# Part of a gated top-2 sum moved to TensorE, and a shortened routing chain, in a two-layer mixture-of-experts kernel

**Profile.** The page is one execution under the profiler, slowest core; times in us unless marked ns, Lnnn a source line. Parts: engine busy times, 40 slices in busy tenths (PEclk is TensorE's granted clock), DMA queues, the critical chain, the costliest instruction groups (busy, mean ns, idle before and its releaser), DMA issues.

```text
span 213.9 us, 4226 instructions
## 1 busy us (share of the span) xinstructions
PE 171.3 (80%) x1180; PEld 144.3 (67%) x1180; DVE 120.1 (56%) x479; ACT 92.6 (43%) x256; POOL 76.6 (36%) x104
## 2 busy tenths in 40 slices
PE   6999999724989999999805998726989999989900
PEld 6766678702369999998702586703389999989800
DVE  0867979789614445454507998999413332411345
ACT  2245864439124343222400674419046655656400
POOL 7294000000577700466760000000777615554600
PEclk9999999995699999999965899755699999999965
DMA  5992000003189876773125000003378756620063
GB/s 166 358 429 88 2 0 2 0 3 100 35 254 309 270 213 188 201 244 126 52 53 180 0 3 0 0 3 98 116 223 293 229 146 174 183 82 37 37 202 107
DMA packets 16965, 27.83 MB, mean 130 GB/s; under 512 B 2472, under 2 KB 8368, under 8 KB 16432
## 3 DMA queue, kind: packets, MB, share of 16 engines
q1 hardware_dynamic: 14752, 22.77, 33.4%
q0 software_dynamic: 2048, 4.20, 6.2%
q10 hardware_dynamic: 144, 0.61, 0.8%
HBM read 23.90 MB, written 3.67 MB: 129 GB/s over the span
## 4 chain that ended last, share of the span: by engine, by line
PE 55%; DVE 21%; DMA 11%; issue 5%; POOL 3%; ACT 2%; DVEq 0%; POOLq 0%
PE bank L1037 22%; PE bank L1052 15%; DMA xblk<-tokens,slot_tok 4%; PE bank L1074 3%; DMA ysel<-answers 3%; DVE work L712 2%; DMA col<-cols 2%; DMA answers<-ysort,slot_pair 2%; PE bank L987 2%; POOL xblk L379 2%; DVE stats L548 2%; DVE ysel L792 2%; PE bank L1027 2%; PE bank L960 2%; DVE top_i L554 1%
## 5 line engine op out<-in xcount | busy, mean ns | idle before, releaser
L379 POOL DMA_INDIRECT xblk<-tokens,slot_tok x32 | 30.5, 954 | 83.5 <-DVE slot_tok L719 74.4
L1037 PE MATMUL bank<-xT,wcur 128*128 x432 | 58.0, 277 | 1.0 <-issue 1.0
L1037 PEld LDWEIGHTS bank<-xT,wcur 128*128 128x128 f32 x432 | 52.5, 192 | 2.0 <-issue 1.5
L384 POOL DMA_INDIRECT answers<-ysort,slot_pair x32 | 31.1, 971 | 35.9 <-DVE ysort L757 34.7
L523 ACT ACTIVATE hidT<-bank,b_sb 128x128 f32<-128x128 f32 x92 | 26.3, 368 | 23.3 <-PE bank L1052 15.7
L778 DVE TENSOR_TENSOR hidT<-act_in,bank 128x256 f32<-128x256 f32 x31 | 13.0, 421 | 26.8 <-PE bank L1052 21.1
L757 DVE SCALAR_TENSOR_TENSOR ysort<-bank,mine,ysort 128x128 f32 x54 | 18.8, 348 | 15.1 <-PE bank L1052 14.4
L1052 PE MATMUL bank<-w_sb,hidT 128*128 x184 | 24.1, 275 | 0.0
L477 ACT ACTIVATE act_in<-bank 128x256 f32<-128x256 f32 x31 | 11.9, 384 | 26.2 <-PE bank L1037 26.2
L1052 PEld LDWEIGHTS bank<-w_sb,hidT 128*128 128x128 f32 x184 | 22.3, 192 | 0.0
L897 PE MATMUL bank<-xnT,ident_wr 128*128 128x512 f32 (+1 forms) x20 | 14.9, 874 | 8.2 <-DVE xin L792 8.2
(11 more groups left out here) (212 smaller groups left out, 277.0 us busy)
## 6 DMA issues: line engine op xcount, KB each, us to landing
wcur<-w SPq DMA_DIRECT2D x54, 256.0 KB, 3.5
wo_sb<-wo SPq DMA_DIRECT2D x2, 1024.0 KB, 8.7
w_sb<-w SPq DMA_DIRECT2D x2, 1024.0 KB
ysel<-answers SPq DMA_DIRECT2D x8, 256.0 KB, 3.4
tokens<-xn SPq DMA_DIRECT2D x4, 256.0 KB, 2.3
col<-cols ACTq DMA_DIRECT2D x1, 600.5 KB, 4.7
xin<-x_tok SPq DMA_DIRECT2D x4, 128.0 KB, 4.6
xblk<-tokens,slot_tok POOLq DMA_INDIRECT x32, 3.7
```

Of the source, the lines that this page charges most:

```text
L379: pool.indirect_dma_start(xblk[:, j, :], None, tokens[m], bass.IndirectOffsetOnAxis(ap=slot_tok[:, j:j + 1], axis=0)).then_inc(blk_in[j], 16)
L384: pool.indirect_dma_start(answers[m], bass.IndirectOffsetOnAxis(ap=slot_pair[:, j:j + 1], axis=0), ysort[:, j, :], None).then_inc(y_out[m] ...
L1037: ins = mm(bank[2 + b % 2][:, c * P:(c + 1) * P], wcur[:, b % WSLOTS, c * P:(c + 1) * P], xT[:, bass.ds(at, 1), :], start=True, stop=True)
```

**Starting point.**

| what | value |
|---|---|
| median of three runs (lowest, highest) | 215.87 us (215.8, 216.54) |
| the profiled execution: time, span | 215.62 us, 213.9 us |
| busy: TensorE, VectorE, ScalarE, GpSimd | 80%, 56%, 43%, 36% of the span |
| store of half of `xn` to `tokens`, issue to landing, median | 2.3 us |
| TensorE's granted clock, 104-107 us, 107-113, 113-117, 117-124, 124-130 | 1.00, 0.65, 0.50, 0.86, 1.00 |
| granted clock, 196-200 us, 200-207, 207-214 | 1.00, 0.81, 0.50 |

**Task.**

```python
def L0_ffn(x, wg, w0, w1, wo):                # 1024 tokens of 128
    top_vals, top_idx = top_k(x @ wg, 2)
    top_w = softmax(top_vals)
    dense_w = sum(one_hot(top_idx, 16) * top_w[..., None], axis=-2)
    for e in range(16):
        out += dense_w[:, e] * ((silu(x @ w0[e]) * (x @ w1[e])) @ wo[e])
...
x = x + attention(ln_c(x))
t = t + L0_ffn(ln_t(t))                       # t: x as tokens
x = x + conv_block(ln_c(x))                   # depthwise 3x3, norm, relu, prune, 1x1, norm, relu, prune
t = t + L1_ffn(ln_t(t))                       # 8 experts, top 2, gelu, biases
```

**Modification.** Sums: VectorE keeps the even tile of each part. For the odd tile ScalarE makes two diagonal matrices of the gates during or behind the experts (`gate_diag`), TensorE multiplies the two answers by them and adds x by an identity, all in one PSUM bank, and ScalarE copies the bank out. Ahead of the sums TensorE runs products that nobody reads (`keep_clock`): seven of 512 columns in layer 0, in place of two that ran behind the first part's sum, and four in layer 1. In layer 0 ScalarE copies all four odd tiles before it normalises the first half.

Routing: two type conversions, one product (`pair_in`) and one conversion ahead of `slot_tok` fall away: the index comparison reads the integers, the sum over experts writes integers, the pair's number is multiplied in the sixteen `in_slot` instructions, and `slot_tok` is worked out from the bank directly, with `slot_pair` behind it. `place` moves ahead of `shift`, and its masking ahead of the scaled `gap`.

```diff
 NB0, NB1 = units_for(E0), units_for(E1)
 PARTS = [slice(t, t + 2) for t in range(0, NT, 2)]
-CLOCK_ROUTE, CLOCK_CONV = 3, 4
+CLOCK_ROUTE, CLOCK_SUM0, CLOCK_SUM1 = 3, 14, 8
 PAD = HH + 2
...
             for q, tiles in enumerate(PARTS):
                 sp.wait_ge(out_ready, q + 1)
+                sp.wait_ge(sum_copy, len(PARTS) + q + 1)
                 sp.dma_start(out[:, tiles, :], xn[:, tiles, :]).then_inc(out_done, 16)
...
                                             bass.IndirectOffsetOnAxis(ap=slot_tok[:, j:j + 1], axis=0)).then_inc(blk_in[j], 16)

+                pool.wait_ge(pairs_done, m + 1)
                 for j in range(NG):
...
                     nc.scalar.copy(attT[:, t % 2, :], bank[6 + t % 2][:, 0:P]).then_inc(att_copy, 1)

+            def gate_weights(m):
+
+                act.wait_ge(gates_made, 2 * m + 2)
+                for q in range(len(PARTS)):
+                    for k in range(TOPK):
+                        nc.scalar.activation(gate_diag[:, q, k, :], ident[:], ACT.Copy, scale=gates[:, 2 * q + 1, k:k + 1]).then_inc(diag_made, 1)
+
+            def copy_sum(m, q, dst):
+
+                act.wait_ge(sum_mm, len(PARTS) * m + q + 1)
+                nc.scalar.copy(dst[:, PARTS[q].stop - 1, 0:C], bank[(2, 3, 5, 6)[q]][:, 0:C]).then_inc(sum_copy, 1)
+
             def route(m):
...


+            gate_weights(0)
             nc.scalar.activation(warm[:, 3:4], eps_t[:, 1:2], ACT.Sqrt)
             act.wait_ge(tables_made, 1)
+            for q in range(2):
+                copy_sum(0, q, x2)
             for hf in range(2):
                 ln_std(4 + hf)
+                if hf == 0:
+                    copy_sum(0, 2, x2)
+                    copy_sum(0, 3, x2)
                 act.wait_ge(shift_done, 2 + hf)
...
                 act.wait_ge(gate_tr, hf + 1)
                 nc.scalar.copy(gateT[:, hf * 512:(hf + 1) * 512], bank[hf][0:E1, :]).then_inc(gateT_done, 1)
+            gate_weights(1)
+            for q in range(len(PARTS)):
+                copy_sum(1, q, xn)

...
                 E, nb = EXP[m], NBLK[m]
                 settle()
-                link(nc.vector.tensor_copy(idx_f[:].rearrange("p (t k) -> p t k", k=TOPK), top_i[:, :, 0:TOPK]))
                 dve.wait_ge(tables_made, 1)
                 oh = onehot[:, :, 0:E]
-                nc.vector.tensor_tensor(oh, idx_f[:].unsqueeze(2).broadcast_to([P, NG, E]), iota_e[:, 0:E].unsqueeze(1).broadcast_to([P, NG, E]),
-                                        ALU.is_equal).then_inc(onehot_done, 1)
+                nc.vector.tensor_tensor(oh.rearrange("p (t k) e -> p t k e", k=TOPK), top_i[:, :, 0:TOPK].unsqueeze(3).broadcast_to([P, NT, TOPK, E]),
+                                        iota_e[:, 0:E].unsqueeze(1).unsqueeze(1).broadcast_to([P, NT, TOPK, E]), ALU.is_equal).then_inc(onehot_done, 1)
                 dve.wait_ge(onehot_done, m + 1)
...
                 incl_, pl = incl[:, 0:E, :], place[:, :, 0:E]

-                link(nc.vector.tensor_tensor_scan(incl_.rearrange("p e g -> p (e g)"), all_ones[:, 0:NG * E], bank[4][:, 0:NG * E],
+                step(nc.vector.tensor_tensor_scan(incl_.rearrange("p e g -> p (e g)"), all_ones[:, 0:NG * E], bank[4][:, 0:NG * E],
                                                   0.0, ALU.mult, ALU.add))
                 dve.wait_ge(std_done, 4 + 3 * m)
                 dve.wait_ge(var_done, 4 + 3 * m)
                 link(nc.vector.reciprocal(rstd[:], std[:]))
+                step(nc.vector.tensor_tensor(pl, bank[3][:, 0:NG * E].rearrange("p (g e) -> p g e", e=E), incl_.rearrange("p e g -> p g e"), ALU.add))
                 nc.vector.scalar_tensor_tensor(out=shift[:], in0=mv[:, :, 0], scalar=-1.0, in1=rstd[:], op0=ALU.mult, op1=ALU.mult).then_inc(shift_done, 1)
+                settle()
+                step(nc.vector.tensor_tensor(pl, pl, oh, ALU.mult))
                 nc.vector.tensor_tensor(gap[:], gap[:], rstd[:], ALU.mult).then_inc(gap_done, 1)
-                link(nc.vector.tensor_tensor(pl, bank[3][:, 0:NG * E].rearrange("p (g e) -> p g e", e=E), incl_.rearrange("p e g -> p g e"), ALU.add))
-                link(nc.vector.tensor_tensor(pl, pl, oh, ALU.mult))
-                link(nc.vector.tensor_reduce(pos[:], pl, AX.X, ALU.add))
-                link(nc.vector.tensor_copy(pos_i[:], pos[:]))
+                settle()
+                with nc.allow_low_precision(reason="whole numbers below 2048, one nonzero term per sum"):
+                    link(nc.vector.tensor_reduce(pos_i[:], pl, AX.X, ALU.add))
+                step(nc.vector.tensor_scalar(pos_blk[:], pos_i[:], P.bit_length() - 1, None, ALU.logical_shift_right))
                 step(nc.vector.tensor_scalar(pos_slot[:], pos_i[:], P - 1, None, ALU.bitwise_and))
-                link(nc.vector.tensor_scalar(pos_blk[:], pos_i[:], P.bit_length() - 1, None, ALU.logical_shift_right))
-                link(nc.vector.tensor_tensor(in_blk[:], pos_blk[:].unsqueeze(2).broadcast_to([P, NG, NG]),
+                settle()
+                step(nc.vector.tensor_tensor(in_blk[:], pos_blk[:].unsqueeze(2).broadcast_to([P, NG, NG]),
                                              iota_j[:].unsqueeze(1).broadcast_to([P, NG, NG]), ALU.is_equal))
-                step(nc.vector.tensor_tensor(pair_in[:], in_blk[:], pair_id[:].unsqueeze(2).broadcast_to([P, NG, NG]), ALU.mult))
                 for g in range(NG):
-                    nc.vector.tensor_scalar(in_slot[:, g, :], iota_p[:], pos_slot[:, g:g + 1], None, ALU.is_equal).then_inc(in_slot_done, 1)
+                    if g == 2:
+                        dve.wait_ge(dve_step, n[0])
+                    nc.vector.tensor_scalar(in_slot[:, g, :], iota_p[:], pos_slot[:, g:g + 1], pair_id[:, g:g + 1], ALU.is_equal, ALU.mult).then_inc(in_slot_done, 1)

                 ends, u = incl_[:, :, NG - 1], slice(0, E - 1)
                 link(nc.vector.tensor_copy(end_i[:, 0:E], ends))
                 link(nc.vector.tensor_scalar(end_low[:, 0:E], end_i[:, 0:E], P - 1, None, ALU.bitwise_and))
                 dve.wait_ge(slot_mm, m + 1)
-                link(nc.vector.tensor_copy(slot_pair[:], bank[5][:, 0:NG]))
-                nc.vector.tensor_scalar(slot_tok[:], slot_pair[:], TOPK.bit_length() - 1, None, ALU.logical_shift_right).then_inc(slots_done, 1)
+                nc.vector.tensor_scalar(slot_tok[:], bank[5][:, 0:NG], 0.5, -0.25, ALU.mult, ALU.add).then_inc(slots_done, 1)
+                nc.vector.tensor_copy(slot_pair[:], bank[5][:, 0:NG]).then_inc(pairs_done, 1)

...
                 dve.wait_ge(egap_done, m + 1)
                 link(nc.vector.tensor_scalar_add(den[:], egap[:], 1.0))
-                link(nc.vector.reciprocal(gates[:, :, 0], den[:]))
-                step(nc.vector.tensor_tensor(gates[:, :, 1], gates[:, :, 0], egap[:], ALU.mult))
-                settle()
+                nc.vector.reciprocal(gates[:, :, 0], den[:]).then_inc(gates_made, 1)
+                dve.wait_ge(gates_made, 2 * m + 1)
+                nc.vector.tensor_tensor(gates[:, :, 1], gates[:, :, 0], egap[:], ALU.mult).then_inc(gates_made, 1)
+                dve.wait_ge(gates_made, 2 * m + 2)

...
             def combine(m, q, x, dst, done, between=None):

-                tiles = PARTS[q]
+                t = PARTS[q].start
                 dve.wait_ge(ysel_in[m][q], 16)
-                for k in range(TOPK):
-                    for t in range(tiles.start, tiles.stop):
-                        ins = nc.vector.scalar_tensor_tensor(out=ysel[:, t, 0, :] if k == 0 else dst[:, t, 0:C], in0=ysel[:, t, k, :], scalar=gates[:, t, k:k + 1],
-                                                             in1=x[:, t, 0:C] if k == 0 else ysel[:, t, 0, :], op0=ALU.mult, op1=ALU.add)
-                        if k == 0:
-                            step(ins)
-                    if k == 0 and between is not None:
-                        between()
-                    settle()
-                ins.then_inc(done, 1)
-
+                step(nc.vector.scalar_tensor_tensor(out=ysel[:, t, 0, :], in0=ysel[:, t, 0, :], scalar=gates[:, t, 0:1], in1=x[:, t, 0:C], op0=ALU.mult, op1=ALU.add))
+                if between is not None:
+                    between()
+                settle()
+                nc.vector.scalar_tensor_tensor(out=dst[:, t, 0:C], in0=ysel[:, t, 1, :], scalar=gates[:, t, 1:2], in1=ysel[:, t, 0, :],
+                                               op0=ALU.mult, op1=ALU.add).then_inc(done, 1)

...
                 dve.wait_ge(x2_done, q + 1)
                 for t in range(tiles.start, tiles.stop):
+                    if t % 2 == 1:
+                        dve.wait_ge(sum_copy, q + 1)
                     row_stats(t, x2[:, t, 0:C])
...
             mm, tr = nc.tensor.matmul, nc.tensor.transpose

-            def keep_clock(halves):
+            def keep_clock(halves, at=7):

                 for n in [512] * (halves // 2) + [256] * (halves % 2):
```

(35 more changed lines are left out.)

**Forecast.** No engine was taken as full; three chains of short steps bound the kernel, in both routings, at the first sum and at the end. Savings of 0.45 + 0.25 + 0.9 + 1.0 = 2.6 us gave 213.2 us, between 211.2 and 215.2 us.

**After the run.** New time over old: 0.9873, so faster.

The changed kernel takes 213.71 us in the median (213.46 to 215.35), where the kernel before took 216.20 us on the same chip; the ratio is 0.9873, with a 95% interval from 0.9825 to 0.9921, so 1.3% less, some 2.7 us; the two medians are 2.5 us apart. The profiled executions have spans of 211.7 and 213.9 us. The kernel before was traced in one of its shortest executions (215.62 us, of 215.6 to 218.3 us on record for its executions at the usual pace), so differences from that trace may come out too small.

A forecast was written before the change was run, and what follows sets the result against it.

The forecast's parts named there:

- the four terms: Savings forecast for the first routing (0.45 us), second routing (0.25), first sum (0.9) and end (1.0), together 2.6 us.
- The routing term: Both routings: VectorE's chain about 1.2 us shorter, but the gather also waits for stored tokens; 0.45 and 0.25 us counted.
- The first sum: Layer 0's sum: statistics close earlier, four odd-tile copies precede normalisation, which starts near 117.3 instead of 118.23 us; 0.9 us.
- The end: Last layer's sum: last load lands near 209.4 us, last store goes near 210.5 instead of 211.5 us; 1.0 us.
- The way in which it could have turned: First sum to taps: sums too sparse, clock at 0.5 through most taps, adding about 4 us, for 217.3 us; slower 0.07.
- a possible extra for the transposes: Transposes on the fuller clock: might run faster and save more than the 2.6 us; no size given.

**Why the prediction was right, and where its steps were not.**

The change was forecast to save 2.6 us of 215.87, for 213.2 us (213.27, exactly); it came to 213.71 us, a ratio of 0.9873 (0.9825 to 0.9921). Direction and size were right. Main cause: three stretches of short steps became shorter. By the two traces the stage of the first gated sum, from the load of the answers to the next index search, fell from 30.91 to 30.22 us; the stretch from the last load to the end fell from 9.96 to 9.56 us; and the two routings fell by 0.34 and 0.42 us up to the first gather. That is 1.85 us of the 2.2 us by which the profiled spans differ; another 0.31 us lies ahead of the first routing (45.27 us, where seven other kernels with the same code there show 44.96 to 45.16), and is not the change's. The larger part of the 1.3% is the sums': with the sums moved and the routing of before the kernel took 0.9913 (0.9882 to 0.9943) of the time before, with the new routing and all sums on VectorE 0.9972 (0.9933 to 1.0011), which by itself is no clear gain. The median moved by a little more than the pair of traces shows; the interval, 1.7 to 3.8 us, holds both. The agreement of the total is in part luck: the four terms, 2.6 us together, came out as 1.85 us in the stages that they name, and each of them had a step that was wrong.

**The routing term, 0.45 and 0.25 us, came out as 0.34 and 0.42 us: the sum was right, the reason wrong.** The prediction said that VectorE's chain to the slot numbers would be 1.2 us shorter, and that the store of the normalised tokens would then hold the gather back. Two things were mistaken. First, the chain was shortened by 0.33 and 0.41 us only. The product that went into the sixteen comparisons was priced at nothing, without a reason; each comparison took 308 ns instead of 247, and together 3.65 us instead of 2.69, so that a saving of 0.42 us was bought for 0.96 us. With a second operation on a constant in place of the second per-partition operand a comparison took 246 ns, so the operand is what costs. Second, the store did not bind. With the product put back as one instruction of its own, both gathers started earlier still, by 0.50 and 0.42 us, with the store where it was, and the kernel took 0.983 (0.9781 to 0.9878) of the time before. The prediction compared the store's landing (about 53.5 us) with the end of the slot numbers (54.2 us); but the gather starts 0.8 to 0.9 us after the slot numbers end, and it should have compared the landing with the gather's own start (55.1 us), which leaves some 1.5 us and not 0.7. With the product put back, the second gather started 0.3 us behind the store's landing and at most 0.09 us later than the slot numbers alone would let it. What a price of zero overstated, a bound that was not there took back: that the sum came out was luck.

**The first sum, 0.9 us forecast, was 0.69 us.** The mechanism is the one named: ScalarE copies all four odd tiles before it normalises the first half, and the chain of the changed kernel runs over the third part's landing, the products of two parts and the last copy, to a normalisation at 117.03 us (117.3 forecast). As its first load was issued earlier, at 110.03 us against 110.60 before, the stretch from there counts: 7.00 us, where it was 7.63 before and 6.7 by the forecast. The forecast put one part's products and a copy, 1 us, behind the last landing; that load landed as foreseen, 5.8 us after the first issue, at 115.9 us, but TensorE was at the third part's products until 116.16 us, 0.3 us more. With the sums put back on VectorE and two unread products behind the first part's sum, as before, this stage was 30.88 us, so the moved sums, with the unread products ahead of them, are its cause.

**The end, 1.0 us forecast, was 0.40 us.** This term was mis-sized: that is by the pair of traces, and 0.4 to 0.7 us over all the traces (9.37 to 9.56 us with moved sums and unread products, 9.96 to 10.11 us with the sums on VectorE). The prediction let the last load land 4.0 us after its issue and put the last store 1.1 us behind the landing, after one part's three products and a copy. In the changed kernel's trace the last load, issued at 203.6 us, landed after 4.4 us, at 208.0 us; TensorE ended the third part's products at 208.14 us and the fourth's at 209.03 us, ScalarE the copy at 209.32 us, and the last store was issued at 209.4 us, 1.4 us behind the landing. So of what the forecast missed some 0.4 us are a later landing and some 0.3 us the work behind it. Why the load took longer is open; in the five traces with moved sums it took 4.3 to 4.4 us, in the three with the sums on VectorE 3.9 to 4.3 us. Most of the stretch that is left is the loads' own: 5.9 of 9.56 us, from the first issue to the last landing.

**The way in which it could have turned, a granted clock of 0.5 during the taps, did not happen, and the runs show why.** In the changed kernel TensorE is granted 1.00 from 107 to 130 us: seven unread products fill most of the wait for the answers, and the sums' own products, 3.18 us busy out of 4, bridge to the taps. With the sums taken away and the unread products left, TensorE is idle for 6.35 us, the clock is 0.50 (1.2 GHz), the first eight tap products take 6.14 us instead of 3.72, and the kernel is level with the one before (1.0027, 0.9996 to 1.0057). With the unread products taken away and the sums left, the sums run at 0.50, 1.28 us a part instead of 0.69 to 0.93; both stages are then longer in its trace than in that of the kernel before (31.77 against 30.91 us, 10.47 against 9.96 us), while the taps, behind the sums' products, take 3.72 us. The Trainium skill (TensorE: Matmul & The Clock Gate, Part 1) says that the slow state is the default and that activity releases it; these stretches agree. The prediction gave the clock no part in its sum, only in the danger and in a possible extra for the transposes; the unread products are a condition of the gain: without them the kernel took 0.9969 (0.9939 to 0.9999) of the time before, level with the new routing alone (0.9972).

**What to carry to other kernels.**

An instruction that is folded into a repeated one costs its added price times the count: measure the repeated one with the added operand first (here 61 ns times 16, nearly 1 us, against the 0.42 us saved). Before a wait is called binding, compare when it is met with when the waiting engine has in fact started, not with when its other input was ready. Work moved to TensorE is priced at the clock that is granted there and then; what keeps it granted is part of the change, on either side of the moved work.

**What the runs showed of the hardware.**

A comparison of 128 x 128 fp16 elements on VectorE took 247 ns with one per-partition int32 operand, 244 to 248 ns with a second operation on a constant, and 306 to 313 ns with a second per-partition int32 operand. The Trainium skill (VectorE: DVE Perf Modes, Scalar operands) says that such operands are converted on load and that two of them must share a type. Both were int32 here, and the second one cost 61 ns; no run shows the conversion by itself.

Between the end of the last number that a gather reads and the start of that gather on GpSimd lay 0.78 to 0.9 us in every kernel run here, whether or not the profile named the store as what ended the wait. In the changed kernel's second routing the profile named the store, which landed 0.1 us behind the numbers, and the gap was 0.78 us, as in the kernel before, where it named the numbers: a named releaser is no evidence of a cost.
